# Three more unit products for couples 16 to 18, and another sharing-out of the unit sums

## The chip, the cores and the metric

One core of a Trainium2 chip runs the whole program. The metric is the device time in microseconds (us) of one execution; three executions of the kernel before took 362.77, 362.86 and 364.72 us, median 362.86 us.

## The reference

40 embedding tables of 64 columns are looked up for 512 samples. Every pair of fields (780 of them) has its own 64x64 matrix; the pair's value is a bilinear form. A small network follows. All is fp32.

```
e = stack([tbl_f[ids[:, f]] for f in range(40)], axis=1)      # 512 x 40 x 64
viW = einsum('bpd,pde->bpe', e[:, i_idx], W)                  # W: 780 x 64 x 64
z = einsum('bpe,bpe->bp', viW, e[:, j_idx])                   # 512 x 780
h = relu(concat([z, dense_ctx], 1) @ W_top1 + b_top1)         # 796 -> 512
h = relu(h @ W_top2 + b_top2)                                 # 512 -> 256
y = h @ W_top3
```

## The kernel before

**Couples and slots.** Fields are taken two by two as 20 couples. The transposed embeddings of a couple (128 rows of field and column by 512 samples) stand in `x`. Couples 0 and 2 are made by matmuls with one-hot masks ("hot"). The other 18 are gathered by GpSimd, eight indirect DMAs each (`gather`, L386). Couples 1, 3, 4, 5 (octet 0) and 6, 7, 8, 9 (octet 1) are also kept untransposed in `kept`.

The bilinear forms are computed in 200 slots. A slot is a TensorE product of two matmuls (one for each side, that is, for each field of a couple) into one of three pairs of PSUM banks (`U_RING`, L120), and a VectorE multiply of 128x1024 values that reads it.

- A **pair slot** (`pair_slot` L650, `multiply` L513) holds two couples for all 512 samples. Its products are summed over the rows by TensorE: after every four pair slots `sum_group` (L681) issues eight matmuls with a selector into `z_ps`.
- A **unit slot** (`unit_slot` L665, `multiply_unit` L528) holds one couple against one whole octet (8 fields) for 128 samples; four unit slots make a unit. Its products lie in one of six buffers (`UNIT_PROD_RING`) and are summed over 64 columns, 16 sums a row, by one of three engines: ScalarE (`sum_unit` L459, sixteen activations of 64 columns with an accumulator, in four pieces), GpSimd (`sum_unit` L407, five halvings and a last add, each waiting for the one before) or VectorE (`reduce_unit` L541, one reduction). The multiply of unit slot k waits until unit slot k-6 is summed (L535).

A unit covers couple m against one octet: `octets_before` (L38) gives the list. Octet 1 is used only for couples up to `LAST_IN_UNITS`; beyond that its four couples come as four pair slots. So before there are 20 units (80 unit slots) and 120 pair slots.

**Order.** Everything is written out ahead. `slot_list` (L70) merges pair and unit slots: an arrival estimate for the couples, and a straight line of due times for units from slot 17 to slot 186. Every other step has a place in slots: a couple is transposed 1.5 slots ahead of its first use (`couple_at`, L171), a selector group 3 slots behind its fourth pair slot (`sum_at`), a GpSimd sum 1.2 slots behind its unit slot, the pieces of a ScalarE sum at 1.2 slots and then `PIECE_STEP` apart (`scalar_pieces`, L154), a VectorE sum at 2.1. Each engine sorts its own steps by these places and runs them strictly in that order, so a step that waits holds all that stand behind it on its engine. On ScalarE the pieces stand between the copies of the single bank `t_ps` (couples, turned unit sums, first-layer parts) and of `z_ps`. On GpSimd the sums stand between the gathers, which run two couples ahead (`GATHER_AHEAD`) and, for couples from 10 on, wait for one of three buffers.

**Engine of a sum.** `summed_by` (L145) takes it from a cycle of five over k; GpSimd's turns go to VectorE while k is below `POOL_FROM` = 20. That makes 32 sums on ScalarE, 36 on VectorE and 12 on GpSimd.

**First layer.** 128 unit sums (eight units) are transposed through `t_ps` in a "turn"; with each of the first three z chunks and turns a stage of four first-layer parts (`STAGES`, L134) runs through `t_ps`, taken by ScalarE in the first stage and added by VectorE in the others. The last z chunk, the second and the third layer follow the slots. SyncE loads weights by `u_ready` (chunks of eight pair slots or two units, 512 KB).

Of the kernel before, what the change touches and what calls it, by code (L numbers as in the profile page):

```python
# [31 lines left out]

LAST_IN_UNITS = 15


def octets_before(m):  # L38
    return [o for o, octet in enumerate(OCTETS) if m not in HOT_COUPLES and m > max(octet) and (o == 0 or m <= LAST_IN_UNITS)]

# [83 lines left out]
GATHER_AHEAD = 2  # L124
LEAD = 1.5
FIRST_LEAD = 0.5
POOL_FROM = 20
UNIT_CYCLE = ("scalar", "vector", "gpsimd", "scalar", "vector")
SCALAR_PIECES = 4
PIECE_STEP = 1.3  # L130
SUM_DELAY = 1.2
REDUCE_DELAY = 1.1
TURN_DELAY = 11
# [9 lines left out]


def summed_by(k):  # L145
    engine = UNIT_CYCLE[k % len(UNIT_CYCLE)]
    return "vector" if engine == "gpsimd" and k < POOL_FROM else engine


def units_summed(k, engine):  # L150
    return sum(summed_by(x) == engine for x in range(k))


def scalar_pieces():  # L154

    pieces = []
    for k in range(UNIT_SLOTS_COUNT):
        if summed_by(k) == "scalar":
            for piece in range(SCALAR_PIECES):
                at = UNIT_AT[k] + SUM_DELAY + PIECE_STEP * piece  # L160
                pieces.append((max(at, pieces[-1][0] + 0.001) if pieces else at, "unit", (k, piece)))
    return pieces
# [57 lines left out]
def tower(nc, dense, ids, ids_t, tables, w_pairs, w_units, w1, b1, w2, b2, w3, y):  # L220
    with ExitStack() as ctx:
# [97 lines left out]
        def wait_unit_summed(eng, k):  # L319
            if summed_by(k) == "scalar":  # L320
                eng.wait_ge(unit_sums_scalar, SCALAR_PIECES * units_summed(k + 1, "scalar"))
            elif summed_by(k) == "gpsimd":
                eng.wait_ge(unit_sums_gpsimd, units_summed(k + 1, "gpsimd"))
            else:
                eng.wait_ge(unit_sums_vector, units_summed(k + 1, "vector"))
# [488 lines left out]
```

## Time and profile before

| | |
|---|---|
| median of three runs | 362.86 us |
| the profiled execution's own time | 363.93 us |
| its span, first to last instruction | 362.1 us |
| TensorE / VectorE busy | 324.5 / 291.5 us |
| ScalarE / GpSimd busy | 148.9 / 180.6 us |
| mean granted TensorE clock | 0.986 |

Busy is the time in which an engine executes an instruction. Matmuls are pipelined and their ends are modelled. Spans on GpSimd are rough.

### The profile page before, as it was taken

Reading aid. Unit: us, or ns where it says so; the run is one execution under the profiler, and the core shown is the slowest. Engines: PE = TensorE matmul, PEld = TensorE weight load, DVE = VectorE, ACT = ScalarE, POOL = GpSimd, SP = SyncE. Lnnn points to the kernel's source line nnn. Section 1 sums busy time; section 2 is a strip of 40 time slices with the busy share of each in tenths; the row PEclk is TensorE's granted clock in tenths of the full one; section 3 lists DMA queues with packets and bytes.
Section 4 is the critical chain, followed back from the end, with each engine's and each line's share of the span. In section 5 each row is a group of like instructions: output and inputs, shape, how many; then the busy total and the mean of one; then the engine's idle time right before and its main releaser. Section 6 shows DMA issues by size and latency. Waiting matters only on the chain.

```text
span 362.1 us, 5079 instructions
## 1 busy us (share of the span) xinstructions
PE 324.5 (90%) x1504; PEld 107.8 (30%) x1504; DVE 291.5 (80%) x284; ACT 148.9 (41%) x1063; POOL 180.6 (50%) x223
## 2 busy tenths in 40 slices
PE   0979969879989899889998979989899999889997
PEld 0323322323323233223333222223233333223232
DVE  1667627897999999999947999999999799996530
ACT  1011000553819547275527645654475417500032
POOL 5787777777777778877673303473203021300000
PEclk9999969998999999999999999999999999999999
DMA  7441514193132122222122011040100100000000
GB/s 219 113 138 24 187 39 141 31 318 116 25 87 84 40 71 77 81 79 72 26 59 66 22 58 60 2 142 5 59 0 2 59 0 2 1 0 2 0 0 0
DMA packets 12356, 22.70 MB, mean 63 GB/s; under 512 B 4405, under 2 KB 4917, under 8 KB 12330
## 3 DMA queue, kind: packets, MB, share of 16 engines
q1 hardware_dynamic: 7722, 17.66, 14.3%
q0 software_dynamic: 4608, 4.73, 6.0%
q8 instruction: 12, 0.20, 0.2%
q14 instruction: 14, 0.11, 0.1%
HBM read 22.38 MB, written 0.00 MB: 62 GB/s over the span
## 4 chain that ended last, share of the span: by engine, by line
PE 69%; POOL 16%; issue 6%; DVE 6%; DMA 2%; ACT 0%; DVEq 0%
PE u_ps L660 26%; PE u_ps L675 18%; POOL kept L400 16%; PE z_ps L692 13%; PE t_ps L698 6%; DVE unit_prod L538 4%; PE u_ps L732 2%; PE t_ps L609 2%; DMA kept<-in_tbl,ids_sb 2%; DVE prod L525 1%; PE u_ps L698 1%; DVE unit_sums L545 1%; DMA ids_sb<-in_ids 1%; PE t_ps L739 1%; PE t_ps L631 0%
## 5 line engine op out<-in xcount | busy, mean ns | idle before, releaser
L525 DVE TENSOR_TENSOR prod<-u_ps,x 128x1024 f32<-128x1024 f32 x120 | 144.0, 1215 | 32.0 <-PE u_ps L660 18.8
L466 ACT ACTIVATE unit_prod<-unit_prod 128x64 f32<-128x64 f32 x512 | 122.9, 242 | 92.9 <-DVE unit_prod L538 92.8
L660 PE MATMUL u_ps<-x,w_pair 64*128 64x512 f32 x480 | 129.1, 633 | 9.3 <-DVE unit_prod L538 7.1
L538 DVE TENSOR_TENSOR unit_prod<-u_ps,kept 128x1024 f32<-128x1024 f32 x80 | 96.6, 1213 | 5.5 <-PE u_ps L675 5.3
L466 ACT ACTIVATION_READ_ACCUMULATOR unit_prod<-unit_prod 128x1 f32 x512 | 96.0, 188 | 0.0
L675 PE MATMUL u_ps<-w_unit,x 64*128 64x512 f32 x320 | 88.4, 629 | 4.6 <-DVE prod L525 3.4
L400 POOL DMA_INDIRECT gathered<-in_tbl,ids_sb x80 | 75.6, 945 | 23.6 <-issue 22.5
L413 POOL TENSOR_TENSOR unit_prod<-unit_prod 128x512 f32<-128x512 f32 (+4 forms) x60 | 36.4, 606 | 87.4 <-DVE unit_prod L538 83.6
L400 POOL DMA_INDIRECT kept<-in_tbl,ids_sb x64 | 65.3, 1020 | 20.8 <-issue 19.2
L660 PEld LDWEIGHTS u_ps<-x,w_pair 64*128 64x128 f32 x480 | 41.3, 190 | 86.8 <-DVE unit_prod L538 34.6
L692 PE MATMUL z_ps<-prod,selector 128*32 128x512 f32 x480 | 57.7, 598 | 0.0
L545 DVE TENSOR_REDUCE unit_sums<-unit_prod 128x16 f32<-128x1024 f32 x36 | 43.5, 1208 | 0.0
L675 PEld LDWEIGHTS u_ps<-w_unit,x 64*128 64x128 f32 x320 | 26.4, 187 | 51.8 <-DVE prod L525 32.5
L442 ACT COPY x<-t_ps 128x512 f32<-128x512 f32 x20 | 11.6, 581 | 62.3 <-PE t_ps L609 35.4
L615 PE MATMUL t_ps<-unit_prod,z_sb 125*64 125x512 f32 x64 | 16.8, 684 | 10.5 <-DVE unit_prod L509 10.5
L692 PEld LDWEIGHTS z_ps<-prod,selector 128*32 128x32 f32 x480 | 12.5, 109 | 41.7 <-issue 33.9
L698 PE MATMUL t_ps<-z_sb,w_sb 128*128 128x512 f32 (+1 forms) x48 | 23.8, 618 | 0.8 <-DVE h_part L555 0.8
L509 DVE TENSOR_SCALAR unit_prod<-h_part,hot_row 125x512 f32<-125x512 int32 x32 | 13.1, 482 | 7.5 <-DMA z_sb<-in_tbl 6.0
L609 PE MATMUL t_ps<-identity,kept 128*128 128x128 f32 x32 | 5.8, 308 | 9.6 <-DMA kept<-in_tbl,ids_sb 8.9
L555 DVE TENSOR_TENSOR h_part<-t_ps,h_part 128x512 f32<-128x512 f32 x8 | 5.5, 691 | 10.2 <-PE t_ps L698 10.2
L698 PEld LDWEIGHTS t_ps<-z_sb,w_sb 128*128 128x128 f32 (+1 forms) x48 | 8.1, 189 | 15.9 <-issue 8.9
L615 PEld LDWEIGHTS t_ps<-unit_prod,z_sb 125*64 125x64 f32 x64 | 5.6, 157 | 20.7 <-issue 16.4
(30 smaller groups left out, 54.3 us busy)
## 6 DMA issues: line engine op xcount, KB each, us to landing
w_pair<-in_w_pairs SPq DMA_DIRECT2D x15, 512.0 KB, 3.7
w_unit<-in_w_units SPq DMA_DIRECT2D x10, 512.0 KB, 3.2
w_sb<-in_w SPq DMA_DIRECT2D x1, 1792.0 KB, 8.2
gathered<-in_tbl,ids_sb POOLq DMA_INDIRECT x80, 2.4
h_part<-in_ids_t SPq DMA_DIRECT2D x4, 256.0 KB
kept<-in_tbl,ids_sb POOLq DMA_INDIRECT x64, 2.4
z_sb<-in_tbl SPq DMA_DIRECT2D x4, 224.0 KB
w_sb<-in_w SPq DMA_DIRECT2D x1, 512.0 KB, 8.6
```

The lines of the kernel that those rows point to most:

```text
L400: nc.gpsimd.indirect_dma_start(out=to, out_offset=None, in_=tables[q], in_offset=bass.IndirectOffsetOnAxis(ap=ids_sb[:, bt, q:q + 1], axis=0),
L413: nc.gpsimd.tensor_tensor(values[:, :, 0:half], values[:, :, 0:half], values[:, :, half:2 * half], ALU.add).then_inc(halved, 1)
L466: last = nc.scalar.activation(product, product, ACT.Copy, accum_out=sums_of(k)[:, side, f:f + 1])
L509: last = nc.vector.tensor_scalar(one_hot[0:HOT_P, n % HOT_RING, a, :], hot_ids[0:HOT_P, c, a, :], hot_row[0:HOT_P, k:k + 1], None, ALU.is_ ...
L525: nc.vector.tensor_tensor(prod[:, n % PROD_RING, :, :], u_ps[:, u:u + SIDES, :], by, ALU.mult).then_inc(prod_ready, 1)
L538: nc.vector.tensor_tensor(unit_prod[:, k % UNIT_PROD_RING, :, :], u_ps[:, at:at + SIDES, :], by, ALU.mult).then_inc(prod_ready, 1)
L545: nc.vector.tensor_reduce(unit_sums[:, bt, UNIT_COLS * u:UNIT_COLS * (u + 1)], values, AXIS.X, ALU.add).then_inc(unit_sums_vector, 1)
L615: last = nc.tensor.matmul(t_ps[a * D:(a + 1) * D, :], hot_table[0:HOT_P, c, a, j * D:(j + 1) * D], one_hot[0:HOT_P, (HOT_TILES * c + j) % ...
L660: last = nc.tensor.matmul(u_ps[:, SIDES * (s % U_RING) + side, :], w_pair[half, c % W_RING, at * P:(at + 1) * P], x[half, movers[side], :] ...
L675: last = nc.tensor.matmul(u_ps[:, SIDES * (s % U_RING) + side, :], x[half, UNIT_LIST[u][0], bt * P:(bt + 1) * P], w_unit[half, c % W_RING, ...
L692: last = nc.tensor.matmul(z_ps[QUAD * q:QUAD * (q + 1), :], selector[:, at:at + QUAD], prod[:, n % PROD_RING, side, :], start=(r == 0), st ...
L698: return nc.tensor.matmul(out, w1_sb[0:rows, z, n * P:(n + 1) * P], z_sb[0:rows, z, :], start=start, stop=stop)
```

## The change

`LAST_IN_UNITS` goes from 15 to 18, so couples 16, 17 and 18 meet octet 1 in three more units (12 unit slots) and not in 12 pair slots. There are then 23 units (92 unit slots), 108 pair slots and still 200 slots; 27 selector groups, not 30; 12 unit weight chunks, not 10, and 14 pair chunks, not 15. The unit sums and dense columns fill three turns exactly (384), where the last had 80 rows. The z chunks are 8, 8, 8 and 3 groups, not 8, 8, 8 and 6. The last stage of parts stands one slot later.

The cycle of the sums becomes one of eight for the first 46 unit slots (five ScalarE, two VectorE, one GpSimd) and one of six after them (three, one, two): 52 on ScalarE, 22 on GpSimd, 18 on VectorE. The pieces of a ScalarE sum stand 0.9 slots apart, not 1.3.

```diff
-LAST_IN_UNITS = 15
+LAST_IN_UNITS = 18
...
-POOL_FROM = 20
-UNIT_CYCLE = ("scalar", "vector", "gpsimd", "scalar", "vector")
+
+POOL_FROM = 46
+EARLY_CYCLE = ("scalar", "vector", "scalar", "scalar", "gpsimd", "scalar", "vector", "scalar")
+LATE_CYCLE = ("scalar", "gpsimd", "scalar", "gpsimd", "scalar", "vector")
 SCALAR_PIECES = 4
-PIECE_STEP = 1.3
+PIECE_STEP = 0.9
...
 def summed_by(k):
-    engine = UNIT_CYCLE[k % len(UNIT_CYCLE)]
-    return "vector" if engine == "gpsimd" and k < POOL_FROM else engine
+    return EARLY_CYCLE[k % len(EARLY_CYCLE)] if k < POOL_FROM else LATE_CYCLE[(k - POOL_FROM) % len(LATE_CYCLE)]
```

## Rows read from the trace of the kernel before

**Rows 1.** The page: busy us (share of the span) and instructions of each engine.
```profile
PE 324.5 (90%) x1504; PEld 107.8 (30%) x1504; DVE 291.5 (80%) x284; ACT 148.9 (41%) x1063; POOL 180.6 (50%) x223
```

**Rows 2.** Chain of waits, around couple 8: start us, us, what.
```profile
75.47 0.95 POOL kept L400
76.72 5.49 DMA kept<-in_tbl,ids_sb
```

**Rows 3.** Timeline of VectorE at slots 31 and 32: start us, us, instruction, idle before.
```profile
85.24 1.23 DVE L538 TENSOR_TENSOR unit_prod<-u_ps,kept 128x1024 f32<-128x1024 f32 x1 [2.49 <-PE u_ps L675]
86.38 1.21 DVE L545 TENSOR_REDUCE unit_sums<-unit_prod 128x16 f32<-128x1024 f32 x1
87.50 1.22 DVE L525 TENSOR_TENSOR prod<-u_ps,x 128x1024 f32<-128x1024 f32 x1
```

**Rows 4.** Windows of VectorE's instructions on u_ps: stretch, us, busy (count), clock, DMA.
```profile
87.40:196.70 109.30, 83.47 (x72) 1.00 0.22 63
196.70:320.20 123.50, 97.08 (x85) 1.00 0.10 33
```

**Rows 5.** Windows of all engines, same stretches: PE, PEld, DVE, ACT, POOL busy (count).
```profile
87.40:196.70 109.30, 103.03 (x496) 34.02 (x488) 100.35 (x89) 59.20 (x437) 81.28 (x97) 1.00 0.22 63
196.70:320.20 123.50, 115.93 (x550) 36.96 (x548) 116.32 (x105) 65.72 (x513) 33.57 (x56) 1.00 0.10 33
```

**Rows 6.** The page's groups: busy us, mean ns | idle before, releaser.
```profile
L466 ACT ACTIVATE unit_prod<-unit_prod 128x64 f32<-128x64 f32 x512 | 122.9, 242 | 92.9 <-DVE unit_prod L538 92.8
L466 ACT ACTIVATION_READ_ACCUMULATOR unit_prod<-unit_prod 128x1 f32 x512 | 96.0, 188 | 0.0
L545 DVE TENSOR_REDUCE unit_sums<-unit_prod 128x16 f32<-128x1024 f32 x36 | 43.5, 1208 | 0.0
L555 DVE TENSOR_TENSOR h_part<-t_ps,h_part 128x512 f32<-128x512 f32 x8 | 5.5, 691 | 10.2 <-PE t_ps L698 10.2
```

**Rows 7.** Timeline of VectorE, multiply, reduction, multiply.
```profile
205.80 1.21 DVE L525 TENSOR_TENSOR prod<-u_ps,x 128x1024 f32<-128x1024 f32 x1
206.93 1.20 DVE L545 TENSOR_REDUCE unit_sums<-unit_prod 128x16 f32<-128x1024 f32 x1
208.06 1.21 DVE L525 TENSOR_TENSOR prod<-u_ps,x 128x1024 f32<-128x1024 f32 x1
```

**Rows 8.** Chain of waits, TensorE: a first-layer part, a selector group, four slots.
```profile
279.54 1.92 PE t_ps L698 x4
...
321.53 1.85 PE z_ps L692 x16
323.39 3.63 PE u_ps L660 x16
```

**Rows 9.** Timeline of ScalarE: first and last of sixteen activations of one unit sum.
```profile
210.43 0.26 ACT L466 ACTIVATE unit_prod<-unit_prod 128x64 f32<-128x64 f32 x1 [2.85 <-DVE unit_prod L538]
...
214.03 0.24 ACT L466 ACTIVATE unit_prod<-unit_prod 128x64 f32<-128x64 f32 x1
```

**Rows 10.** Timelines of TensorE and ScalarE: couple 12 transposed, and copied.
```profile
128.54 0.66 PE L609 MATMUL t_ps<-identity,gathered 128*128 128x128 f32 x4
...
130.69 0.56 ACT L442 COPY x<-t_ps 128x512 f32<-128x512 f32 x1
```

**Rows 11.** Waits over the whole span: us in total, times, longest.
```profile
PEld u_ps L660 <- ACT x L442: 0.4, 1, 0.4
```

**Rows 12.** Timeline of GpSimd: couple 9's last gather; later, a sum between gathers.
```profile
86.71 0.94 POOL L400 DMA_INDIRECT kept<-in_tbl,ids_sb  x1 [0.30 <-issue]
...
136.67 0.94 POOL L400 DMA_INDIRECT gathered<-in_tbl,ids_sb  x1 [0.30 <-issue]
137.63 3.37 POOL L413 TENSOR_TENSOR unit_prod<-unit_prod 128x512 f32<-128x512 f32 x5
...
141.44 0.96 POOL L400 DMA_INDIRECT gathered<-in_tbl,ids_sb  x1
```

**Rows 13.** Timeline of TensorE behind the last slot: the fourth part of the last stage.
```profile
342.93 1.99 PE L698 MATMUL t_ps<-z_sb,w_sb 128*128 128x512 f32 x4 [0.78 <-DVE h_part L555]
```

## The prediction, made before the result was known

> **What bounds the kernel now.** I read the busy shares first. TensorE shows 90%, VectorE 80%, ScalarE 41% and GpSimd 50% [rows 1]; the two engines whose load grows have the most room on average, but the average hides where it lies. So the chain of waits comes next. Up to 82 us it is GpSimd's gathers: the last gather of couple 8 is issued at 76.7 us and lands at 82.2 [rows 2]; VectorE idles 2.49 us and resumes at 85.24 us with slot 31 [rows 3]. Nothing that the change touches makes the gathers of couples up to 9 faster. From slot 32 on the chain is TensorE and VectorE in turn.
>
> I cut that part into two by counting multiplies. Slots 32 to 103 are the 72 multiplies between 87.4 and 196.7 us (109.3 us), and slots 104 to 188 the 85 between 196.7 and 320.2 us (123.5 us) [rows 4]. Slots 189 to 199 and the layers make the rest. For each stretch I set every engine's work against the time.
>
> VectorE: multiply and reduction both start 1.13 us after the instruction before them, though each is shown 1.21 us long [rows 7]; so 1.13 us is the price of either. The early stretch has 72 multiplies and 17 reductions (89 instructions, as [rows 5] count them), 100.6 us. The late one has 85 multiplies, 16 reductions and 4 adds of 0.69 us [rows 5, 6], 116.9 us. It works 92% and 95% of the time.
>
> TensorE: four slots take 3.63 us, so 0.91 a slot; a selector group takes 1.85 us, a first-layer part 1.91 [rows 8], the transposes of a couple or a turn 0.66 [rows 10]. Early: 72 slots (65.5), 10 groups (18.5), 4 parts (7.6), 8 sets of transposes (5.3), in all 96.9 us. Late: 85 slots (77.4), 11 groups (20.4), 4 parts (7.6), 5 transposes (3.3), 108.7 us. So VectorE is the fuller one in both, and 8.7 us (early) and 6.6 us (late) are lost beyond its work; the buffer between the two is three slots.
>
> TensorE's busy 103.0 and 115.9 us in [rows 5] are above these sums, since the record of a matmul that waits in the pipeline is drawn long. The Trainium skill, "Perfetto Trace Analysis", section Identifying the Most-Contended Engine, says that the busy share of matmuls is no measure of how near TensorE is to its limit. By the busy share alone TensorE would be the bound, and only what TensorE loses would come back: the second rival below. The trace leans to the page's side: VectorE's row in the late stretch leaves 7 us idle of 123.5.
>
> **The change, part by part.** The slots stay 200, and a unit slot costs TensorE and VectorE what a pair slot does [rows 4]. The plan of the slots gives these counts.
>
> *Slots 0 to 31.* Bound by the gathers as before. The reduction at 86.38 us [rows 3] goes (unit slots 5 and 7 are now ScalarE's), and slot 32 is 1.1 us earlier: -1.1.
>
> *Slots 32 to 103.* 39 unit slots: 25 sums on ScalarE, 9 on VectorE, 5 on GpSimd; 8 selector groups. VectorE: 81 x 1.13 = 91.5 us, from 100.6. TensorE: 96.9 - 2 x 1.85 = 93.2 us. ScalarE: its activations start 0.24 us apart and the read of the accumulator lies beside them (210.43 to 214.03 for fifteen steps, [rows 9]); so a unit sum costs 3.84 us and not the 242 + 188 ns of [rows 6] sixteen times (6.9). 25 x 3.84 = 96, and the copies that stand between the pieces are 7 couples, a turn and a z chunk (0.6 each) and 4 parts (0.7): 8.2. That is 104.2 us, more than either of the others. ScalarE, 41% busy on average, becomes the bound of this stretch. I add 1.4 us for its own waits at the start: 105.6. Against 109.3 that is -3.7. Bounds: if ScalarE lagged freely (six unit buffers let it be some 10 us behind), VectorE and TensorE would set it, 93.2 + the 8.7 lost before = 101.9 (-7.4); if each copy that TensorE needs were later, see the last rival. Copies are already 1.5 us late at times (couple 12's transposes end at 129.2, its copy starts at 130.69, [rows 10]), and it cost 0.4 us in all [rows 11], because there are slots in the buffer.
>
> *Slots 104 to 188.* 46 unit slots: 22 or 23 on ScalarE (with copies 92 us at most, of some 116: not the bound, though copies will often find it busy), 15 or 16 on GpSimd, 7 on VectorE; 10 groups. VectorE: 92 x 1.13 + 2.8 = 106.8 us, from 116.9. TensorE: 108.7 - 1.85 = 106.8. Both equal. The 6.6 us lost before stay (the stage of four parts, where TensorE works alone for 7.6 us, makes most of them), and two engines with equal work and three slots between wait for each other more: I take 3 us, between 0 and the 6.6 once more. 106.8 + 6.6 + 3 = 116.4: -7.1, bounds -10.1 and -3.5.
>
> *GpSimd.* A sum put between gathers pushes the next gather from 136.67 + 1.24 to 141.44, by 3.5 us [rows 12]. Six sums are now early. Unit slot 4 (slot 25) stands behind couple 9's last gather (86.71): done at about 91.3 us, and needed by slot 36 at about 92.5. Unit slot 12 stands behind two more couples' gathers (20 us): done at 114.9, needed by slot 51 at about 114 to 115. Both just in time: 0 to 2 us, I take 0. The gathers of couples 10 to 13 come 3.5 to 10 us later, and land before their transposes. Late: 16 sums at 3.5 us (56) and two or three couples' gathers (10 each), under 90 of 116 us; a sum held up by a couple's gathers (10 + 3.5) is due six unit slots later, some 15 us. Cost nothing; what queues behind a late sum is the next gathers, and TensorE's transposes behind those.
>
> *Tail.* Eleven pair slots and two groups as before. The last stage stands a slot later, so one more of its parts comes behind the last slot, with the wait for VectorE's add that [rows 13] shows: +0.8. The third turn has 128 columns, not 80: under 0.2 us. Weight chunks: one more 512 KB load, three deep ahead, with DMA 0.1 to 0.2 busy [rows 4]: nothing.
>
> Sum: -1.1 - 3.7 - 7.1 + 0.8 = -11.1. From the profiled execution's own 363.9 us: 352.8. That execution stands 1.1 us above the median of the runs, so **351.8, say 352 us**.
>
> **The rivals.**
> 1. *ScalarE's lag stays in the buffers.* Full gain: -1.1 - 7.4 - 10.1 + 0.8 = -17.8, that is 346.1, or 345 at the median. For it: late copies cost nothing before. Against it: 104.2 us of work doesn't fit in 101.9 unless the lag is carried over, and in-order copies stand behind the pieces. 0.2.
> 2. *TensorE is the bound already.* Only three selector groups return: -5.6 + 0.8, 358 at the median. For it: 90% busy. Against it: its own sums above. 0.17.
> 3. *ScalarE's late copies stop TensorE: slower.* Between slot 86 and 92 the turn, couple 14 and four parts pass one bank, and each must be copied by a ScalarE that is now full, before TensorE fills it again; every couple's first use waits for such a copy, too. There are 12 copies in the early stretch. If each holds TensorE for 2.5 us (two and a half pieces of 0.96), it needs 93.2 + 30 = 123.2 us, +13.9, and in all +6.5: 369 at the median. It decides against the change from about 2 us a copy. Against it: [rows 11]. 0.08.
> 4. *GpSimd's sums are late* (an in-order queue with gathers in it), 2 us at four places: some 8 us of the gain gone, 360. 0.05.
>
> **How the numbers follow.** 352 (349 to 356) has 0.5. The range takes in rivals 1 and 2 and the bounds of the stretches: 345 to 360; outside lie rival 3 and some of 1 and 4. Within 0.5% of 362.9 (361.0 to 364.7) is what a measurement can't tell from no change: 0.05, from the upper ends of 2 and 4. Slower 0.08, faster 0.87.
>
> **What would show it.** Right: the multiply of slot 32 near 86.4 us; slots 32 to 103 in about 105 us with ScalarE nearly without idle time in them and few waits of TensorE for it; slots 104 to 188 in about 116 us with VectorE near 92% busy; more of the chain on ScalarE. Waits of TensorE for copies of ScalarE of several us each mean rival 3, a VectorE that waits for GpSimd's sums rival 4, an early stretch under 103 us rival 1, and a late one above 120 rival 2. A unit sum on ScalarE longer than 3.84 us, or multiplies longer than 1.21 us beside more GpSimd sums, would make all of it wrong.

## The result: 1.2% faster, a third of what was forecast

The changed kernel took 357.17, 357.59, 359.86 and 360.16 us, median 358.7, beside a median of 362.8 for the kernel before: ratio 0.9881, 95% interval 0.9839 to 0.9923. The forecast was 352 us (ratio 0.970), range 345 to 360. The profiled execution took 357.59 us; its span is 355.8 us, 6.3 us less than before. The two shorter runs had a mean granted clock of 0.990, the two longer ones 0.981; the profile is one of the shorter, and so it shows more gain than the median.

**The profile after.** Busy shares and, of the chain of waits, the engines' shares:

```profile
PE 315.2 (89%) x1456; PEld 107.2 (30%) x1456; DVE 271.8 (76%) x266; ACT 224.3 (63%) x1703; POOL 211.1 (59%) x283
...
PE 58%; POOL 15%; ACT 14%; issue 6%; DVE 3%; DMA 2%; DVEq 0%; ACTq 0%
```

VectorE lost 19.7 us of work and ScalarE gained 75 [rows 1]. ScalarE is now 14% of the chain; in the kernel before it was none.

The two stretches again, cut at the same slots as in [rows 4]: VectorE's instructions on u_ps (one of the 73 started just ahead of the cut), and all engines as in [rows 5].

```profile
84.80:195.70 110.90, 83.47 (x73) 0.98 0.23 63
195.70:313.20 117.50, 96.54 (x85) 1.00 0.14 42
```

```profile
84.80:195.70 110.90, 102.10 (x484) 35.00 (x482) 93.02 (x82) 100.05 (x786) 75.78 (x96) 0.98 0.23 63
195.70:313.20 117.50, 112.73 (x520) 36.41 (x516) 106.36 (x96) 94.34 (x758) 70.83 (x114) 1.00 0.14 42
```

The early stretch (slots 32 to 103) took 110.9 us where before it took 109.3, though VectorE had 7 instructions less. TensorE had only 12 matmuls less in it: of a selector group's matmuls, sixteen a group, 148 lay between the cuts before and 144 after, so nine groups in both. The late stretch (slots 104 to 188) took 117.5 where before it took 123.5, with 176 such matmuls before and 144 after.

| | forecast | measured (spans) |
|---|---|---|
| up to slot 32 | -1.1 | -2.6 (87.4 to 84.8) |
| slots 32 to 103 | -3.7 | +1.6 |
| slots 104 to 188 | -7.1 | -6.0 |
| tail | +0.8 | +0.7 (41.9 to 42.6) |
| sum | -11.1 | -6.3 |

Who waited for whom in the early stretch (us, times, longest):

```profile
DVE unit_prod L539 <- PE u_ps L676: 7.0, 7, 1.9
...
ACT unit_prod L467 <- DVE unit_prod L539: 5.6, 6, 2.2
ACT h_part L453 <- PE t_ps L699: 5.0, 4, 2.1
...
PE u_ps L676 <- ACT x L443: 3.6, 2, 2.2
...
DVE prod L526 <- ACT x L443: 2.8, 3, 1.3
```

Three engines wait in a ring: ScalarE for multiplies of VectorE, TensorE and VectorE for couples that ScalarE copies, VectorE for TensorE's products. ScalarE is busy 100 of 110.9 us and idle for 10.9, nearly all of it in the second and third line (multiplies, and the first-layer parts that it takes over from TensorE).

Couple 10 shows how it comes about. TensorE, ScalarE and VectorE of the changed kernel, in their timelines:

```profile
103.96 0.66 PE L610 MATMUL t_ps<-identity,gathered 128*128 128x128 f32 x4
...
107.83 3.60 PE L676 MATMUL u_ps<-w_unit,x 64*128 64x512 f32 x8 [2.15 <-ACT x L443]
```

```profile
106.15 0.26 ACT L467 ACTIVATE unit_prod<-unit_prod 128x64 f32<-128x64 f32 x1 [1.03 <-DVE unit_prod L539]
...
107.12 0.56 ACT L443 COPY x<-t_ps 128x512 f32<-128x512 f32 x1
```

```profile
104.90 1.22 DVE L539 TENSOR_TENSOR unit_prod<-u_ps,kept 128x1024 f32<-128x1024 f32 x1
106.03 2.35 DVE L526 TENSOR_TENSOR prod<-u_ps,x 128x1024 f32<-128x1024 f32 x2
109.76 1.22 DVE L539 TENSOR_TENSOR unit_prod<-u_ps,kept 128x1024 f32<-128x1024 f32 x1 [1.38 <-PE u_ps L676]
```

The transposes of couple 10, which slot 48 is the first to use, are done at 104.6 us. The copy stands in ScalarE's order behind the first piece of the sum of slot 45, whose multiply VectorE starts at 104.90. ScalarE idles 1.03 us for that multiply, runs the piece, and copies at 107.12, 2.5 us late. TensorE stops for 2.15 us, and then VectorE for 1.38 us. TensorE's lead of three slots is of no help, for the copy waits for VectorE to come up to slot 45.

Something else falls on the same place. TensorE's row of the changed kernel in two windows: stretch, us, busy (count), clock, DMA.

```profile
107.00:109.50 2.50, 1.67 (x5) 0.71 0.59 211
109.50:112.00 2.50, 2.50 (x10) 0.61 0.09 13
```

TensorE's granted clock, 1.00 in the 3 us before, fell to the lower of its two levels (1.2 GHz of 2.4) for part of both windows, after TensorE had paused 1.48 us for couple 9 and 2.15 us for couple 10. The products of slots 48 and 49 took 3.60 us. In the run without early GpSimd sums below, with the same two pauses and the clock at 1.00, they took 1.99:

```profile
107.93 1.99 PE L676 MATMUL u_ps<-w_unit,x 64*128 64x512 f32 x8 [2.15 <-ACT x L443]
```

So some 1.6 us at this place are the clock's. Little of it is left at the end of the stretch: that run, with five more reductions on VectorE, reached slot 104 at the same time (195.7 and 195.8 us).

### The profile page after: what moved, and what is told of

Same layout as the page of the kernel before. It is cut to its first block, busy times and chain, and to the rows that moved or that the text cites. A ratio compares the mean times of both kernels' runs of the same rounds, so it can differ in the third digit from the quotient of the medians.

```text
span 355.8 us, 5658 instructions
## 1 busy us (share of the span) xinstructions
PE 315.2 (89%) x1456; PEld 107.2 (30%) x1456; DVE 271.8 (76%) x266; ACT 224.3 (63%) x1703; POOL 211.1 (59%) x283
## 4 chain that ended last, share of the span: by engine, by line
PE 58%; POOL 15%; ACT 14%; issue 6%; DVE 3%; DMA 2%; DVEq 0%; ACTq 0%
PE u_ps L661 19%; PE u_ps L676 18%; POOL kept L401 15%; ACT unit_prod L467 12%; PE z_ps L693 10%; PE t_ps L699 7%; DVE unit_prod L539 3%; PE u_ps L733 2%; DMA kept<-in_tbl,ids_sb 2%; PE t_ps L610 1%; PE u_ps L699 1%; ACT x L443 1%; DMA ids_sb<-in_ids 1%; PE t_ps L740 1%; DVE h_part L556 0%
## 5 line engine op out<-in xcount | busy, mean ns | idle before, releaser
L467 ACT ACTIVATE unit_prod<-unit_prod 128x64 f32<-128x64 f32 x832 | 199.3, 242 | 32.4 <-DVE unit_prod L539 32.2
L526 DVE TENSOR_TENSOR prod<-u_ps,x 128x1024 f32<-128x1024 f32 x108 | 129.9, 1216 | 36.4 <-PE u_ps L661 15.9
L467 ACT ACTIVATION_READ_ACCUMULATOR unit_prod<-unit_prod 128x1 f32 x832 | 156.9, 189 | 0.0
L661 PE MATMUL u_ps<-x,w_pair 64*128 64x512 f32 x432 | 115.7, 624 | 5.3 <-DVE unit_prod L539 5.2
L539 DVE TENSOR_TENSOR unit_prod<-u_ps,kept 128x1024 f32<-128x1024 f32 x92 | 110.7, 1214 | 11.8 <-PE u_ps L676 11.6
L676 PE MATMUL u_ps<-w_unit,x 64*128 64x512 f32 x368 | 101.2, 631 | 6.6 <-ACT x L443 4.6
L414 POOL TENSOR_TENSOR unit_prod<-unit_prod 128x512 f32<-128x512 f32 (+4 forms) x110 | 66.7, 606 | 57.3 <-DVE unit_prod L539 50.2
L699 PE MATMUL t_ps<-z_sb,w_sb 128*128 128x512 f32 x48 | 23.7, 617 | 3.7 <-DVE h_part L556 1.6
L616 PE MATMUL t_ps<-unit_prod,z_sb 125*64 125x512 f32 x64 | 15.5, 642 | 11.1 <-DVE unit_prod L510 11.1
L546 DVE TENSOR_REDUCE unit_sums<-unit_prod 128x16 f32<-128x1024 f32 x18 | 21.7, 1207 | 0.0
L699 PEld LDWEIGHTS t_ps<-z_sb,w_sb 128*128 128x128 f32 x48 | 8.1, 189 | 18.4 <-issue 8.9
```

Of the source, the lines that this page charges most:

```text
L414: nc.gpsimd.tensor_tensor(values[:, :, 0:half], values[:, :, 0:half], values[:, :, half:2 * half], ALU.add).then_inc(halved, 1)
L467: last = nc.scalar.activation(product, product, ACT.Copy, accum_out=sums_of(k)[:, side, f:f + 1])
L526: nc.vector.tensor_tensor(prod[:, n % PROD_RING, :, :], u_ps[:, u:u + SIDES, :], by, ALU.mult).then_inc(prod_ready, 1)
L539: nc.vector.tensor_tensor(unit_prod[:, k % UNIT_PROD_RING, :, :], u_ps[:, at:at + SIDES, :], by, ALU.mult).then_inc(prod_ready, 1)
L546: nc.vector.tensor_reduce(unit_sums[:, bt, UNIT_COLS * u:UNIT_COLS * (u + 1)], values, AXIS.X, ALU.add).then_inc(unit_sums_vector, 1)
L616: last = nc.tensor.matmul(t_ps[a * D:(a + 1) * D, :], hot_table[0:HOT_P, c, a, j * D:(j + 1) * D], one_hot[0:HOT_P, (HOT_TILES * c + j) % ...
```

## The experiments

Each comparison is with runs of the kernel before on the same chip, whose median went from 361.8 to 364.7 us between the sets; so ratios are compared. "Lateness" is the time from the end of a couple's transposes to the start of its copy, read off the timelines.

The length of the early stretch also depends on when slot 32 comes, and that differs by chance from profile to profile (last section). So here are the starts of three multiplies in each profile, in us:

| kernel or run | slot 32 | slot 60 | slot 104 |
|---|---|---|---|
| before | 87.5 | 128.5 | 196.8 |
| changed | 84.9 | 128.1 | 195.8 |
| units alone | 87.7 | 130.3 | 198.9 |
| sharing-out alone | 88.1 | 126.6 | 195.4 |
| less for ScalarE early | 85.2 | 127.8 | 195.4 |
| copies ahead | 84.5 | 126.0 | 192.9 |
| longer lead | 89.0 | 128.0 | 195.9 |
| no early GpSimd sums | 85.3 | 126.5 | 195.7 |
| the same, copies ahead | 83.9 | 123.3 | 192.2 |
| ScalarE's early work halved | 83.4 | 124.1 | 190.0 |
| late sharing-out only | 86.0 | 129.9 | 200.8 |

**The units alone, the sharing-out alone.**

```diff
-LAST_IN_UNITS = 15
+LAST_IN_UNITS = 18
```

> Only LAST_IN_UNITS = 18, with the sums shared as before (cycle of five, pieces 1.3 apart): 92 unit slots, 38 of their sums on VectorE. Theory A (the time of the first half is set by ScalarE in the changed kernel, and the units by themselves are no gain, since VectorE was the fullest engine): three selector groups less on TensorE (5.6 us), two or three reductions more on VectorE (3 us), so within 3 us of the kernel before, 361 to 365 us. Rival B (TensorE is the bound, and every selector group that goes comes back): 5 us faster than before, 357 to 358 us, with the sharing-out worth nothing.

Measured: ratio 1.0036 (1.0001 to 1.0071). Not faster, if anything slower. All engines in its two stretches:

```profile
87.60:198.80 111.20, 101.95 (x478) 33.96 (x476) 102.37 (x91) 69.66 (x525) 74.81 (x92) 0.98 0.23 61
198.80:321.00 122.20, 114.46 (x520) 35.86 (x518) 117.90 (x107) 73.63 (x583) 46.20 (x72) 1.00 0.13 39
```

The early stretch is 1.9 us longer than before, although ScalarE is busy for only 70 of 111 us in it. The copies of couples 9 and 10 are 2.4 and 2.6 us late all the same (before: 0.0 both), and TensorE waits 3.8 us for couples, where in [rows 11] it was 0.4. That lateness does not need a full ScalarE. It need not be what made the stretch longer, though: VectorE has two more reductions in it (91 instructions, not 89), 2.3 us by the prediction's price, and the clock fell near couple 10 here too.

> Only the sums shared out anew (both cycles, pieces 0.9 apart), with LAST_IN_UNITS = 15: 80 unit slots. Theory A: VectorE has some 20 reductions less, but ScalarE still has five of eight early sums and holds TensorE with late copies: slots 32 to 103 take 108 to 111 us as in the changed kernel, the later half gains some 5 us; 358 to 361 us. Rival B: no gain, 362 to 364 us.

(The changed kernel with `LAST_IN_UNITS = 15`.) Measured: 0.9832 (0.9799 to 0.9865); early stretch 107.3 us, late 117.8. So the sharing-out alone brings all the gain of the change, and the units nothing. Rival B falls, and with the run before it "TensorE is the bound": three selector groups less changed nothing. The theory held for the gain, which was somewhat larger than it said (357.2 us, not 358 to 361), but not for the early stretch (107.3, not 108 to 111). Part of that is the start: slot 32 came 3.3 us later than in the changed kernel and slot 104 only 0.5 us sooner. The other part is in the counts. With 92 unit slots spread over the same slots, 39 fall into slots 32 to 103; with 80 it is 33. ScalarE then has 21 sums there (87.6 us busy), not 25.

**Less for ScalarE in the early part.**

```diff
-EARLY_CYCLE = ("scalar", "vector", "scalar", "scalar", "gpsimd", "scalar", "vector", "scalar")
+EARLY_CYCLE = ("scalar", "vector", "scalar", "vector", "gpsimd", "scalar", "vector", "scalar")
```

> The changed kernel with one ScalarE sum of eight given back to VectorE in the first 46 unit slots (scalar, vector, scalar, vector, gpsimd, scalar, vector, scalar). Theory A: ScalarE's early work falls from some 104 us to 85, VectorE's rises from 91.5 to 97 us for slots 32 to 103; the copies that TensorE waits for come in time, and that stretch takes 106 to 108 us where the changed kernel took 110.9: 355 to 357 us at the median. Rival (ScalarE is not what holds the stretch, VectorE and TensorE waiting for each other does): 5 more reductions of 1.13 us make it slower, 360 to 364 us.

Measured: 0.9872 (0.9816 to 0.9929), not told apart from the changed kernel; early stretch 110.2 us. ScalarE was busy for 83.3 us of it, not 100, and yet the stretch got shorter by 0.7 us only, with VectorE's five more reductions (98.4 us busy, not 93.0) on the other side. The expectation missed. The copies of couples 9 and 10 were still 2.4 and 2.5 us late, and TensorE waited for them as before, 3.6 us in two waits, the longest 2.2.

A quantity of work that falls by 17 us and a wait that doesn't move by 0.1: this wait comes from the place of the copies (theory A2 of the next expectations), not from ScalarE's load.

**The place of the copies.**

```diff
-            steps = [(banked[k][0] + 0.02, *banked[k][1:]) for k in scalar_banks]
+            steps = [(banked[k][0] + 0.02 - (1.0 if banked[k][1] == "couple" else 0), *banked[k][1:]) for k in scalar_banks]
```

> The changed kernel, with ScalarE's copies of the couples placed one slot earlier in ScalarE's own order, nothing else moved: a copy then stands ahead of the pieces of the unit sum that it now waits behind. Theory A2 (what the early stretch loses is that a copy stands behind pieces which wait for the multiply of a slot just before, so that TensorE's lead of three slots is gone at every couple): the copies start within 1.5 us of the transposes, not 2.4 to 3.5 us, TensorE and VectorE wait less for them (11 us in all in the changed kernel), and slots 32 to 103 take 106 to 108 us, not 111: 354 to 356 us. Rival (ScalarE's amount of work is the bound, or the waiting is only moved): within 1 us of the changed kernel.

Measured: 0.9743 (0.9701 to 0.9785), clear of the changed kernel's interval; a median of 355.0 us. Early stretch 108.4 us, 2.5 less. Lateness of couples 9 and 10: 1.4 and 1.3 us; TensorE's waits for their products fell from 3.6 to 1.5 us in the stretch, and its clock stayed at 1.00. How much of the 2.5 us is the clock, this run can't say; the pair of runs without early GpSimd sums, further on, has the clock at 1.00 in both. The stretch stayed above the 106 us that was the lower end of the expectation, and the trace shows the next wait, VectorE at slot 51 and GpSimd before it:

```profile
114.24 2.36 DVE L539 TENSOR_TENSOR unit_prod<-u_ps,kept 128x1024 f32<-128x1024 f32 x2 [3.00 <-POOL unit_sums L421]
```

```profile
110.51 3.33 POOL L414 TENSOR_TENSOR unit_prod<-unit_prod 128x512 f32<-128x512 f32 x5
113.92 0.21 POOL L421 TENSOR_TENSOR unit_sums<-unit_prod 128x16 f32<-128x16 f32 x1
```

It is unit slot 12's sum, which stands behind two couples' gathers on GpSimd's queue. VectorE had been idle since 111.2 us.

The same edit in the kernel before is the control:

> The kernel before, with ScalarE's copies of the couples placed one slot earlier. Theory (late copies cost time only where ScalarE is laden by the new sharing-out or the moved unit slots; before, TensorE waited 0.4 us for them): the same as before within 1 us. Rival (copies one slot earlier are worth 3 us in any kernel, and what they gave on top of the changed kernel says nothing of its loss): 359 to 361 us.

Measured: 1.001 (0.9976 to 1.0044). Couples 9 and 10 were not late there to begin with; couple 12, 1.5 us late before, no longer was, and nothing came of it. So the edit has no gain of its own, and late copies are a loss of the order that the units bring.

**The same, by a longer lead.**

```diff
-LEAD = 1.5
+LEAD = 2.5
```

> The changed kernel with couples transposed and copied 2.5 slots ahead of their first use, not 1.5. Theory A2: a copy 2.4 to 3.5 us late is then still in time (a slot is 1.1 to 1.5 us), as in the run before, 354 to 356 us. Rival (TensorE's and VectorE's own work and the stage of parts are the bound): the same as the changed kernel within 1 us.

Measured: 0.9802 (0.9767 to 0.9838). The early stretch took 106.9 us, 4.0 less than in the changed kernel, with copies 2.3 and 2.2 us late; TensorE waited 1.5 us for them, not 3.6. But slot 32 came at 89.0 us, not 84.9, and slot 60 and slot 104 stand where they stood in the changed kernel. So the run does not show that a copy in time is worth 4 us: the stretch lost at its start what it gained. Two things put slot 32 back. Couple 8's last gather was issued at 78.1 us, not 74.8, which is chance; and with the longer lead TensorE waits for a couple's gathers one slot earlier, ahead of slots that need nothing of it. Which weighs more, one profile can't tell. The expected time (354 to 356) was missed: 357.9.

**The pieces further apart, and GpSimd's early sums.**

```diff
-PIECE_STEP = 0.9
+PIECE_STEP = 1.3
```

> The changed kernel with PIECE_STEP back at 1.3: a copy that TensorE waits for has fewer pieces of a sum ahead of it, while each unit sum ends later. Theory A (copies late behind pieces): copies of couples start sooner, TensorE's waits for ScalarE (7 us in slots 32 to 103) shrink, 1 to 3 us faster than the changed kernel. Rival (ScalarE's own work is the bound whatever its order): the same within 1 us, or slower where the next multiply waits for a sum.

Measured: 0.9863 (0.979 to 0.9936), not told apart from 0.9881. Early stretch 110.6 us, couples 9 and 10 2.4 and 2.5 us late as before: the piece in front of the copy is the first of its sum, and the step does not move it.

```diff
-EARLY_CYCLE = ("scalar", "vector", "scalar", "scalar", "gpsimd", "scalar", "vector", "scalar")
+EARLY_CYCLE = ("scalar", "vector", "scalar", "scalar", "vector", "scalar", "vector", "scalar")
```

> The changed kernel with the six early GpSimd sums given to VectorE. If they held anything (unit slot 12 is summed just when slot 51 needs it, gathers come 3.5 us later each), slots 32 to 103 get shorter by 1 us or more in spite of five more reductions (5.6 us of work on VectorE, some of it in idle time). If they held nothing, the stretch takes 111 to 114 us.

Measured: 0.9851 (0.9804 to 0.9899); early stretch 110.4 us, with 87 instructions on VectorE, not 82. Neither of the two expected outcomes quite: 0.5 us shorter, too little to tell. Copies 9 and 10 were 2.4 and 2.5 us late, as in the changed kernel, but the clock did not fall. With the copies in front:

> Copies of the couples one slot earlier on ScalarE, and the six early GpSimd sums on VectorE. In the run with the copies alone VectorE waited 3.0 us at slot 51 for GpSimd's sum of unit slot 12, which stands behind two couples' gathers. Theory (once the copies are in time, that sum is the next wait): 2 to 3 us faster than with the copies alone, 352 to 354 us. Rival (five reductions more, 5.6 us, cost as much as the wait): within 1 us of it.

Measured: 0.9805 (0.9731 to 0.9878), its interval overlaps that of the copies alone; early stretch 108.3 us against 108.4. The 3.0 us wait for GpSimd was gone, and the time was not: VectorE had five more reductions (97.95 us busy, not 92.68). The rival held. Beside the run before it, which differs by the place of the copies alone and has the clock at 1.00 as well, the early stretch went from 110.4 to 108.3 us: 2.1 us for the copies' place without the clock's part (the ratios of these two, 0.9851 and 0.9805, are not told apart).

**How much ScalarE's work matters.**

```diff
-                for n in range(piece * each, (piece + 1) * each):
+                for n in range(piece * each, piece * each + (2 if k < POOL_FROM else each)):
```

> The changed kernel, where ScalarE leaves out eight of the sixteen activations of each unit sum in the first 46 unit slots (half of those sums stay zero): its early work falls from 104 to some 56 us with the order of its steps unchanged. If the amount of ScalarE's work sets the stretch, slots 32 to 103 take under 106 us. If the place of the copies does, half of that gain at most: 108 us or more.

(The sums that are left out are set to zero at the start by one more VectorE instruction; an earlier form of the run, without that, gave no time. This kernel leaves out half of each early ScalarE sum, so its output is not the reference's.)

Measured, two timed runs: 0.9749 (0.9663 to 0.9835). All engines in the early stretch:

```profile
83.20:189.90 106.70, 98.67 (x474) 33.61 (x476) 92.61 (x82) 56.38 (x410) 75.65 (x96) 1.00 0.23 63
```

106.7 us, 4.2 less than the changed kernel: between the two expected marks. The two causes are not parted by it, for the copies of couples 9 and 10 came sooner too (1.4 and 2.0 us late), and the clock stayed at 1.00. What it does show is a floor: with ScalarE at half its work the stretch still takes 106.7 us, with a wait for GpSimd at slot 51 (2.5 us) in it. With ScalarE at half its work VectorE is busy 87% of the stretch and TensorE, by the prices of the prediction, too.

**Only the late part.** A sharing-out near that of before (ScalarE two of five, VectorE three of five, GpSimd none) for the first 46 unit slots, in the changed kernel:

```diff
-EARLY_CYCLE = ("scalar", "vector", "scalar", "scalar", "gpsimd", "scalar", "vector", "scalar")
+EARLY_CYCLE = ("scalar", "vector", "vector", "scalar", "vector")
```

> The changed kernel with the sharing-out of before for the first 46 unit slots (ScalarE two of five, VectorE three of five), the new one after them. If the early re-sharing brought nothing (slots 32 to 103 took 111.2 us with the old sharing-out and 111.0 with the new one), this is within 1.5 us of the changed kernel, 356 to 360 us; the whole gain is the late one. If the early part is worth what the prediction gave it (3.7 us), 361 us or more.

Measured: 1.0028 (0.9989 to 1.0066): no gain at all. Its early stretch took 114.8 us (VectorE busy 106.9), its late one 118.3. But this is not the sharing-out of before: it gives VectorE 22 of the 39 early sums, where the cycle of before, with GpSimd in it from unit slot 20, gives it 18. Four reductions more are 4.5 us at 1.13 us each, about what the stretch is longer than the 111.2 us of the units alone. So the 3.9 us from 114.8 to 110.9 are not what the early re-sharing gained over the old one. The better comparison is the units alone against the changed kernel: 111.2 and 110.9 us early, 122.2 and 117.5 us late. By these profiles the new sharing-out gained nothing to speak of in the early stretch and 4.7 us in the late one.

**Without the units, and more copies in front.**

> The copies one slot earlier and the new sharing-out, but LAST_IN_UNITS = 15. It says what the three units are worth once the copies are in time. Theory (the units take three selector groups from TensorE, and their cost was only that they moved unit slots forward, in front of the copies): slower than with the three units, 356 to 359 us. Rival (the units are worth nothing in any order): 354 to 356 us.

Measured: 0.9775 (0.9711 to 0.9839), a median of 354.4 us. Against 0.9743 with the units: not told apart. The rival held; the three units are worth nothing measurable here even with the copies one slot ahead.

> Sharing-out new, LAST_IN_UNITS = 15, and not the couples' copies alone but also the turns and the first stage's parts one slot earlier on ScalarE. If the first stage of parts (some 12 us between slots 92 and 103) loses to copies behind pieces, 1 to 2 us under 354.4 us; if it is TensorE's own 7.6 us and its turns with one bank, the same within 1 us, or slower, since ScalarE waits for parts ahead of its sums.

Measured: 0.9753 (0.9688 to 0.9819), a median of 353.8 us; early stretch 106.8 us by the same slots (108.3 without it), but the two are not told apart by their ratios.

> Sharing-out new, LAST_IN_UNITS = 15, copies one slot earlier, and PIECE_STEP 1.3. If fewer pieces ahead of a copy still help, 1 us or more under 354.4 us; if the copies are now in time, the same within 1 us.

Measured: 0.9813 (0.9733 to 0.9894), early stretch 106.9 us: no help.

The versions with the copies in front (0.9743, 0.9775, 0.9753) beat the kernel before. Against the changed kernel (0.9839 to 0.9923) the first and the third are clear; the second's interval ends where that one begins. Which of the three is best the runs don't tell.

## Why the prediction was wrong

*Up to slot 32.* Right in kind. Slot 32's multiply started 2.26 us after slot 31's in [rows 3], and 1.14 us after it now. The further 1.5 us are not the change's: a gather that ran beside VectorE's one-hot masks took less time than in the profile before (see the last section), and couple 8's last gather was issued at 74.8 us, not 76.7 [rows 2].

*Slots 32 to 103: the step that failed.* The forecast took ScalarE as the bound and set its work (104.2 us) plus **1.4 us "for its own waits at the start"** as the length. The work was near: 100 us busy. The idle time was mis-sized: 10.9 us, not 1.4 (5.6 for multiplies, 5.0 for the parts). And that ScalarE's work sets the length was right for a third of the stretch only. From 129 to 165 us the chain of waits runs through its sums almost alone, in pieces such as this one:

```profile
150.42 14.44 ACT unit_prod L467 x120
```

Before and behind that it runs through TensorE nearly all the time, and the stretch is no shorter where ScalarE is far from full: 111.2 us with 70 us of work (the units alone), 110.2 us with 83 us, each with more reductions on VectorE. An engine that is full and also hands TensorE its operands in order isn't kept busy by the others; they wait for each other in a ring. Two runs size parts of the loss, and they overlap, so they don't add up: 2.5 us return when the couples' copies stand one slot further ahead (2.1 in the pair where the clock plays no part), 4.2 when ScalarE has half the work. The lower bound of 101.9 us, "if ScalarE lagged freely", was too low as well, by its term "8.7 lost before": with ScalarE at half its work the stretch was 106.7, which is 13.5 above the 93.2 it gave TensorE. The prediction had the mechanism as its slower rival (2.5 us for each of 12 copies) and set it against a wait of 0.4 us in a profile in which ScalarE was busy 59 of 109 us. Two copies, those of couples 9 and 10, did cost TensorE 3.6 us between them; the later ones, up to 3.5 us late, stopped its slots hardly at all and held VectorE for 2.8 us in three waits.

*Units at no cost.* The forecast took two selector groups (3.7 us) from TensorE's early sum and one (1.9 us) from the late one, and set against it only the sums that the moved unit slots bring to each engine. Between the cuts of the trace the early stretch has nine groups before and after; the saving lies ahead of it and in the late one. And alone the units gave 1.0036. What was overlooked: with six more unit slots in the early stretch, all unit slots stand at other places relative to the copies. The places stood in the plan that the prediction counted from, but it took the lateness from the kernel before, in which the copies of couples 9 and 10 had none.

*Slots 104 to 188.* -6.0 against -7.1, within its bounds (-10.1 to -3.5). VectorE's 106.8 us plus 10.7 us lost: the 9.6 us taken were near. TensorE's 106.8 counted ten groups where nine lie between the cuts (a group is 1.85 us), and the plan has 45 unit slots there, not 46; neither changes the sum, which VectorE's term carries.

*GpSimd.* "Just in time" was right for unit slot 12: in the changed kernel its sum ended at 112.9 us and the multiply of slot 51 started at 115.3. There was no wait for a GpSimd sum in that trace, and a 3.0 us one as soon as the copies were in time.

*Tail.* +0.7 for +0.8, by one more part with its wait behind the last slot.

*The rivals.* Not the second, TensorE as the bound, whose 358 us the result comes near to by luck: the units alone disprove it. The fourth (GpSimd late) did not happen. The result is the forecast's late stretch, an early one without its gain, and a small part of the third. The rest of the gap to the forecast at the median is that the profile before stood 1.1 us above its median and the one after 1.1 us below: of the 6.3 us between the profiles 4.1 are left between the medians.

What stays open: of the 5.3 us by which the early stretch missed its 105.6, the place of the copies accounts for 2.1 to 2.5. Which share of the rest is the bank that the turn, couple 14 and four parts pass in slots 86 to 92, and which is ScalarE's load in itself, no run parts; nor what, beside the pauses, made the clock fall.

## What to carry to other kernels

When work is moved onto an idle engine, look at what that engine hands to the bottleneck and at which instruction stands right in front of it in its queue: a copy behind a piece that waits for the bottleneck's own last result closes a ring, and here a buffer of three slots did not cover it. A sum of busy times is a lower bound for an engine, and the nearer two or three engines come to it, the more idle time is to be added. Compare runs by when they reach a point, too, and not by the length of a stretch alone: one that starts late by chance can look short. If a change moves things by an order that is computed from counts, count again what falls into each stretch; an edit that is free by its instructions can cost by where it puts the others.

## What the runs showed of the hardware

A gather's issue on GpSimd takes 0.94 us, and often longer beside VectorE's one-hot comparisons (`TENSOR_SCALAR`, sixteen in a row from 21.8 us on in the changed kernel). GpSimd of the changed kernel:

```profile
26.25 2.07 POOL L401 DMA_INDIRECT kept<-in_tbl,ids_sb  x1 [0.30 <-issue]
28.63 0.94 POOL L401 DMA_INDIRECT kept<-in_tbl,ids_sb  x1 [0.30 <-issue]
```

In the kernel before one gather took 4.45 us there; over the profiles the longest went from 1.28 to 4.84 us, with the same instructions. The gathers bound the first 80 us, and over the sixteen profiles couple 8's last one was issued anywhere from 74.2 to 78.1 us. The Trainium skill, "SBUF — State Buffer", section Who interferes with whom, says that VectorE's tensor_scalar may enter a mode that takes the port pair it shares with GpSimd, and that whoever comes second waits for the whole instruction. The traces agree in that every gather issue over 1.1 us lay beside these VectorE instructions, though some beside them took 0.94 us; that the port is the cause, no run here shows.

A unit sum on GpSimd (3.35 us for its five halvings) and multiplies on VectorE (1.22 us, one operand in PSUM) did not lengthen each other at 22 sums any more than at 12.

TensorE's granted clock fell near slot 48 in the changed kernel and in four other runs, all with couple 10's copy 2.5 or 2.6 us late. It stayed at 1.00 there in the kernel before, in all the runs with that copy in time or less late, and in one with the same lateness (no early GpSimd sums) and in the one with the longer lead (2.2 us late). While it was down, two slots' products took TensorE 3.60 us (slots 48 and 49 of the changed kernel), and 1.99 us with the clock at 1.00.
